# Loading the input rows of an attention and feed-forward block in four parts on two queues

## The diff under test

The rows come in four loads of two tiles (128 KB), parts 0 and 2 issued by SyncE, parts 1 and 3 by ScalarE, each with a semaphore of its own; in DRAM a partition's piece is 1 KB instead of 2 KB. VectorE waits for each part just ahead of its first statistics, and the order of statistics, aggregates and variances is shifted to fit. ScalarE waits for a part ahead of norming it. `first_heads` and `other_heads` move ahead of the statistics; `w_column` moves from before the norming of tiles 4 and 5 to after that of tiles 6 and 7, with the other column work behind it. VectorE clears three tiles of `V` instead of two, ScalarE five instead of six. The first group of warm-up matmuls has 12 instead of 14.

```diff
+CLEARED_BY_DVE = 3
-WARM_UP = [14, 2, 1, 2]
+WARM_UP = [12, 2, 1, 2]
...
-        s_x = [sem(f"s_x{i}") for i in range(2)]
+        s_x = [sem(f"s_x{i}") for i in range(len(STEPS))]
...
         def load_rows(engine, i):
-            engine.dma_start(X[:, OT * i:OT * (i + 1), :],
-                             x_in[OWN * i:OWN * (i + 1), :].rearrange("(p t) c -> p t c", p=P)).then_inc(s_x[i], 16)
+
+            half, part = divmod(STEP * i, OT)
+            engine.dma_start(X[:, STEPS[i], :],
+                             x_in[OWN * half:OWN * (half + 1), :].rearrange("(p t) c -> p t c", p=P)[:, part:part + STEP, :]
+                             ).then_inc(s_x[i], 16)
...
         def _(sp):
             load_rows(sp, 0)
+            load_rows(sp, 2)
...
             load_rows(act, 1)
+            load_rows(act, 3)
             act.wait_ge(s_zero, 2)
-            nc.scalar.copy(V[:, STEP:, :, :].rearrange("p t h v -> p (t h v)"),
-                           zero[:, :].to_broadcast([P, (TILES - STEP) * H * VW])).then_inc(s_vz, 1)
-
-            act.wait_ge(s_x[0], 16)
+            nc.scalar.copy(V[:, CLEARED_BY_DVE:, :, :].rearrange("p t h v -> p (t h v)"),
+                           zero[:, :].to_broadcast([P, (TILES - CLEARED_BY_DVE) * H * VW])).then_inc(s_vz, 1)
+
             for i, tiles in enumerate(STEPS[:OT // STEP]):
+                act.wait_ge(s_x[i], 16)
                 act.wait_ge(s_stat, i + 1)
...
-            nc.vector.memset(V[:, 0:STEP, :, :].rearrange("p t h v -> p (t h v)"), 0.0).then_inc(s_vz, 1)
+            nc.vector.memset(V[:, 0:CLEARED_BY_DVE, :, :].rearrange("p t h v -> p (t h v)"), 0.0).then_inc(s_vz, 1)
...
+            first_heads()
+            other_heads()
             dve.wait_ge(s_x[0], 16)
-            for t in (0, 1, 2):
-                statistics(t)
+            statistics(0)
+            statistics(1)
             aggregates(0)
+            dve.wait_ge(s_x[1], 16)
+            statistics(2)
+            variances(0)
             statistics(3)
-            variances(0)
-            dve.wait_ge(s_x[1], 16)
+            aggregates(1)
+            dve.wait_ge(s_x[2], 16)
             statistics(4)
-            aggregates(1)
+            variances(1)
             statistics(5)
-            variances(1)
-            statistics(6)
             aggregates(2)
             neg_mean(0)
+            dve.wait_ge(s_x[3], 16)
+            statistics(6)
+            variances(2)
             statistics(7)
-            variances(2)
             aggregates(3)
             neg_mean(1)
             variances(3)
-            first_heads()
+            norm(2)
+            norm(3)
             w_column()
-            norm(2)
-            other_heads()
             w_magnitude()
             w_first_heads()
-            norm(3)
             w_by_head()
```

## What the kernel has to compute

```python
def _layernorm(x, axis=-1, eps=1e-05):
    m = jnp.mean(x, axis=axis, keepdims=True)
    v = jnp.var(x, axis=axis, keepdims=True)
    return (x - m) / jnp.sqrt(v + eps)

def attention(inputs, rotation_params, entangle_params):      # inputs (4, 1024, 128), 16 heads of 8 channels
    x = inputs.reshape(B, T, 16, 8).transpose(0, 2, 1, 3)
    q = x * rotation_params[None, :, None, :]
    k = x * entangle_params[None, :, None, :]
    scores = jnp.einsum('bhid,bhjd->bhij', q, k) / sqrt(8)
    return merge_heads(jnp.einsum('bhij,bhjd->bhid', softmax(scores), x))

def _bitlinear(x, w_latent):
    scale = jnp.clip(jnp.mean(jnp.abs(w_latent), axis=1, keepdims=True), 1e-05, None)
    tern = jnp.clip(jnp.round(w_latent / scale), -1.0, 1.0)
    return x @ (tern * scale).T                                # the value of the straight-through form

def ffn(x, fast_b, w_fc, w_proj, u, v, gate):                  # hidden 512, rank 16
    h = _bitlinear(x, w_fc) + gate * (x @ v.T @ fast_b.T @ u.T)
    r = jnp.maximum(h, 0.0)
    return _bitlinear(r * r, w_proj)

x = x + attention(_layernorm(x), rotation, entangle)
x = x + ffn(_layernorm(x), fast_b, w_fc, w_proj, u, v, gate)
```

## The kernel as it stood

| what | before |
|---|---|
| time, median of 3 runs (lowest to highest) | 89.06 us (88.94 to 89.14) |
| profiled execution: its own time / span of the slowest core | 89.05 us / 87.3 us |
| spans of the 8 cores | 86.5 to 87.3 us |
| granted TensorE clock, all cores | 1.000 |
| busy: PE / DVE / ACT / POOL | 77.3 / 42.2 / 71.0 / 23.9 us |
| chain that ended last: PE / ACT / DMA / DVE | 45% / 40% / 5% / 4% of the span |
| load of the rows, issue to landing | 4.3 us (SyncE), 4.4 us (ScalarE) |

### Profiler output for the unedited kernel

One profiled execution on the slowest core, in us unless ns is written; L12 is line 12 of the kernel. 1 busy time (PEld: TensorE's weight loads), 2 busy tenths in 40 slices (PEclk: granted clock), 3 DMA queues, 4 the chain that ended last, 5 costly groups with the idle time before them and its releaser, 6 DMA issues.

```text
span 87.3 us, 1604 instructions; the slowest of 8 cores (86.5 to 87.3 us)
## 1 busy us (share of the span) xinstructions
PE 77.3 (89%) x631; PEld 27.9 (32%) x632; DVE 42.2 (48%) x123; ACT 71.0 (81%) x84; POOL 23.9 (27%) x40
## 2 busy tenths in 40 slices
PE   2995894999999878999999998899899989999970
PEld 1331332122222111211431311211354344668960
DVE  4268899999969700303075200030166045558460
ACT  4946705989999999998989999999999999707530
POOL 5919209990002999960000000000000000000030
PEclk9999999999999999999999999999999999999999
DMA  0766100001988989610000000000000000000003
GB/s 0 232 107 132 38 0 11 0 8 20 109 199 129 123 181 158 145 29 4 0 0 0 0 0 8 0 0 0 0 0 8 0 0 0 8 0 0 0 0 120
DMA packets 3898, 3.85 MB, mean 44 GB/s; under 512 B 1184, under 2 KB 2736, under 8 KB 3888
## 3 DMA queue, kind: packets, MB, share of 16 engines
q1 hardware_dynamic: 3744, 3.45, 21.3%
q10 hardware_dynamic: 144, 0.26, 0.8%
HBM read 1.09 MB, written 0.26 MB: 16 GB/s over the span
## 4 chain that ended last, share of the span: by engine, by line
PE 45%; ACT 40%; DMA 5%; DVE 4%; issue 2%; DVEq 0%; ACTq 0%
ACT E L447 37%; PE psum L593 17%; PE psum L513 9%; PE psum L576 5%; DMA X<-in_x 5%; PE psum L636 4%; PE psum L639 4%; ACT XN L435 2%; DVE bn L758 2%; PE psum L614 1%; PE psum L611 1%; PE psum L632 1%; DVE XT L838 1%; ACT squares L440 1%; PE psum L600 1%
## 5 line engine op out<-in xcount | busy, mean ns | idle before, releaser
L447 ACT ACTIVATE E<-psum 128x1024 f32<-128x1024 f32 (+2 forms) x64 | 57.9, 1033 | 1.7 <-PE psum L513 0.7
L593 PE MATMUL psum<-E,V 128*32 128x512 f32 (+1 forms) x320 | 33.9, 516 | 0.2 <-ACT E L447 0.2
L576 PE MATMUL psum<-QT,KT 64*128 64x512 bf16 (+1 forms) x128 | 14.7, 326 | 2.8 <-ACT E L447 2.8
L419 POOL TENSOR_TENSOR y<-projected,X 128x256 f32<-128x256 f32 x1 | 0.7, 726 | 45.1 <-ACT projected L465 45.1
L593 PEld LDWEIGHTS psum<-E,V 128*32 128x32 f32 x320 | 7.2, 108 | 15.0 <-issue 7.5
L576 PEld LDWEIGHTS psum<-QT,KT 64*128 64x128 bf16 x128 | 4.3, 94 | 21.6 <-ACT E L447 20.5
L513 PE MATMUL psum<-Q_with_shift,K 32*128 32x512 f32 x56 | 8.0, 639 | 0.4 <-ACT E L447 0.4
L474 PE MATMUL psum<-warm 128*128 128x512 bf16 x18 | 6.8, 530 | 1.6 <-DVE warm L750 1.5
L966 DVE COPY o_sb<-psum 128x256 f32<-128x256 f32 (+1 forms) x3 | 1.5, 514 | 9.0 <-PE psum L593 9.0
L1029 DVE COPY W<-psum 128x512 f32<-128x512 f32 x2 | 1.4, 692 | 9.2 <-PE psum L625 9.2
L414 POOL TENSOR_TENSOR w_above<-w_above,w_below 128x512 f32<-128x512 f32 x2 | 2.9, 1464 | 8.4 <-DVE w_below L958 8.4
(11 more groups left out here) (122 smaller groups left out, 82.9 us busy)
## 6 DMA issues: line engine op xcount, KB each, us to landing
KT<-KS SPq DMA_DIRECT2D x6, 256.0 KB, 4.7
QT<-QS SPq DMA_DIRECT2D x6, 128.0 KB, 4.4
X<-in_x ACTq DMA_DIRECT2D x1, 256.0 KB, 4.4
X<-in_x SPq DMA_DIRECT2D x1, 256.0 KB, 4.3
w_fc<-in_L_ffn_w_fc SPq DMA_DIRECT2D x1, 256.0 KB, 4.0
w_proj<-in_L_ffn_w_proj SPq DMA_DIRECT2D x1, 256.0 KB, 5.4
out<-y SPq DMA_DIRECT2D x2, 128.0 KB, 1.7
u_sb<-in_L_ffn_u SPq DMA_DIRECT2D x1, 32.0 KB, 4.4
```

The costliest lines, as they stand in the source:

```text
L447: nc.scalar.activation(E[:, at:at + banks, :].rearrange("p k n -> p (k n)"), psum[:, HALF * first:HALF * (first + banks)], ACT.Exp, bias=s ...
L576: last = nc.tensor.matmul(bank(unit_bank(n) + bk)[:, width * i:width * (i + 1)], KT[rows, x, P * jt:P * (jt + 1)], QT[rows, x, P * tiles[0 ...
L593: last = nc.tensor.matmul(o_bank[VW * h:VW * (h + 1), columns], V[:, jt, HG * g + h, :], E[:, at, width * i:width * (i + 1)], start=start, ...
```

## Measured

Run time went down by 1.1%.

| what | before | after |
|---|---|---|
| time, median (lowest to highest) of 17 runs | 89.14 us (88.94 to 89.87) | 88.30 us (87.81 to 95.59) |
| ratio after to before | | 0.989, 95% interval 0.9867 to 0.9914 |
| profiled execution: span of the slowest core | 87.3 us | 86.6 us |
| spans of the 8 cores | 86.5 to 87.3 us | 85.8 to 86.6 us |
| granted TensorE clock by core | 1.000 | 0.996 to 1.000 |

The change makes the kernel about 1.1% faster (0.8 us between the medians).

A forecast was written before the change was run, and what follows sets the result against it. The prediction took the serial opening, up to the copy of the transposed rows, to bound the kernel. Its terms, -0.75 - 0.1 + 0.15, gave -0.7 us, 89.06 to 88.4 us, with 87.9 to 89.1 us in 8 cases of 10.

The forecast's parts named there:

- Serial opening: From the start to the copy of the transposed rows at 9.95 us: nothing overlaps it, so time saved reaches the end whole.
- First parts land earlier: Row loads: parts 0 and 1, first in their queues, land 0.7 to 0.8 us earlier; statistics start at about 4.35 us.
- The last parts in time: Parts 2 and 3 land at some 5.1 to 5.3 us, letting GpSimd's four inverse deviations (2.69 us) shift sooner by as much.
- Two statistics instead of three ahead of the first aggregates: VectorE's opening: fewer statistics ahead of the first aggregates give perhaps another 0.1 us.
- Column work behind the last norming: Four small operations, partly overlapped, now between the last norming and the copy of the transposed rows: 0.15 to 0.2 us more.
- The clears and the second issues fit in idle time: In the opening, the clears and second load issues, about 0.4 us each, fit in idle time.
- The dropped warm-ups fit in idle time: In the opening, the two dropped warm-up matmuls fit in idle time; no separate size was given.

## Afterwards

### Why the prediction was right in direction and size, and which of its terms were not

**Main cause.** The kernel is 1.1% faster because the rows are loaded in four parts of 128 KB (parts 0 and 2 one behind the other on SyncE's queue, 1 and 3 on ScalarE's) instead of two of 256 KB, so that the statistics of the first tiles start while the later tiles are still under way. With nothing but the four loads and their waits put into the kernel before, the ratio was 0.988 (0.984 to 0.992), that of the whole change 0.989 (0.987 to 0.991). With the two loads and the 14 warm-ups of before put back into the changed kernel, it was 0.998 (0.995 to 1.001).

**Serial opening: right.** The prediction said that time saved ahead of the copy of the transposed rows reaches the end whole. On the slowest cores the copy started 0.71 us earlier (9.95 to 9.24), and from there to the end it was 77.35 us before and 77.36 after.

**First parts land earlier: right, and by about the forecast size on the latest core.** Forecast was 0.7 to 0.8 us, from the rate of the transfer. On the core whose rows come last, the first statistics started at 5.09 us before. They started at 3.79 in the profile of the changed kernel, but at 4.24 with the split alone in the kernel before and at 4.39 in the changed kernel with 14 warm-ups, 0.70 to 0.85 us earlier; each is one execution. In the mean of the cores it was 4.64 before and 3.62 after. In the traces of the changed kernel the first part of each queue landed ahead of its second on every core (SyncE's at 3.3 to 3.8 us, its second at 4.0 to 5.6), so it is the order within each queue that brings half of the rows forward. The Trainium skill, page "DMA: Bandwidth & Descriptors", section "Issuing engines are not separate DMA queues", says that loads started by different engines run on the same DMA engines and interleave. The traces agree: on the slowest core before, the two full loads, one of each queue, took 4.3 and 4.4 us, landing side by side.

**The last parts in time: this step failed.** The prediction let parts 2 and 3 land at 5.1 to 5.3 us and took them to be no limit, so that all of GpSimd's inverse deviations would shift forward together. On three of eight cores of the changed kernel VectorE waited for part 2, until 5.37 to 5.62 us, and these were the three cores with the latest copy of the transposed rows. On the slowest, part 2 was issued at 1.25 us and took 4.35 us; from the end of the wait to the copy it was another 3.62 us. The copy doesn't need the rows of part 2: it takes tiles 0 to 3, but the scaled mean that ScalarE needs to norm them stands behind the wait for part 2 in VectorE's queue. From the slowest core before to the slowest after, the 0.71 us is the balance of two terms: the rows that VectorE waits for last are in 0.54 us later (5.60 against 5.06), and the way from there to the copy is 1.25 us shorter (9.24 less 5.60 is 3.64; 9.95 less 5.06 is 4.89), nearly all of it, 1.23 us, ahead of that scaled mean, as the statistics of two tiles are left ahead of it instead of seven. That the sum of the prediction, 0.7 us, hit this figure is luck on such a core: its terms describe the cores that don't wait, and those gained 0.41 to 1.54 us, each by how late its rows had been.

In other executions the first part sets the end, as the prediction had it. With the split alone the latest core started its statistics at 4.24 us and its copy at 9.10, with 14 warm-ups in the changed kernel at 4.39 and 9.25, and neither waited for part 2. So two limits lie close together, 9.1 to 9.25 us either way. A run that pushed part 2 back confirms the one that the prediction left out: with a small load issued ahead of part 2, all cores waited for it until 6.34 to 6.84 us, the 3.61 us behind the wait stayed where the clock was full, and the kernel took 90.34 us, part of that from the lower clock that came with it.

**Two statistics instead of three ahead of the first aggregates, 0.1 us: nothing.** The first inverse deviation starts 0.13 us sooner behind the first statistics (1.16 us on core 0 before, 1.03 on core 5 after), but the copy doesn't: 4.86 us from first statistics to copy on the cores that wait for nothing more, in both kernels.

**Column work behind the last norming, 0.15 to 0.2 us: nothing.** The copy waits for ScalarE's squares, and starts 0.62 to 0.64 us behind their start on every core before and after, 9.32 to 9.95 and 8.60 to 9.24. In the changed kernel the last column operation ends at about the time at which the copy starts (9.32 and 9.24 us on the slowest core), before it ended 0.18 us ahead of it. So the room was used up and nothing was paid.

**The clears and the second issues fit in idle time: right on the cores that count.** On cores 0, 2 and 6 of the changed kernel the first part was in at 3.27 to 3.47 us, and VectorE began at 3.48 or 3.49, when the clears and two columns were done. None of them would have been the slowest by it.

**The dropped warm-ups fit in idle time: right for the change, but they guard the clock.** With 14 instead of 12 the changed kernel measured 0.988. With the rows landing late it is another matter: with two loads and 12 warm-ups the kernel was 0.6% slower than before, with 14 equal to it. In the first, the four cores with late rows ran at the granted clock 0.5, from some time between 7.6 and 9.5 us until some time between 11.0 and 12.9, 0.3 us more up to the first exponential. The Trainium skill, page "TensorE: Matmul & The Clock Gate", section "HAM oscillation — how this bites in real kernels", describes a TensorE that waits for a DMA and resumes at the lower clock. These runs agree in part: TensorE waits for the first normed tile, behind the landing of the rows, but on nine of the ten profiled cores that fell the transposes began at full clock, and it fell 0.5 to 2.1 us later. Nor does the length of the pause alone decide it: all seven pauses of 1.58 us and more, between the warm-ups and the first transpose, were followed by the lower clock, and of the shorter ones (the 1.48 us of the changed kernel's slowest core among them) most were not but three were, the shortest with 0.57 us and a second pause of 0.59 behind two transposes.

By kernels it is plainer. Of the profiled cores with 12 warm-ups, none of 8 fell below full clock before 14 us in the changed kernel, 4 of 8 did with two loads and 5 of 8 with part 2 pushed back, both with late rows, and 1 of 8 with the scaled mean moved ahead of the wait for part 2; with 14 warm-ups none of 32 did, in four kernels. The mean granted clock of every core over its span is on record for every execution; it was 0.981 or less on 33 of 96 cores with two loads and 12 warm-ups, on 27 of 32 with part 2 pushed back, on 7 of 88 with the scaled mean moved, on 2 of 128 in the changed kernel, and on 8 of 312 in the kernel before. In the three other kernels with 14 warm-ups (the changed one, the changed one with two loads, the split alone) it was so on 2 of 184. So 14 warm-ups make it rare and not impossible. The 2 of 128 are single cores (0.979 and 0.977) in the two executions of the changed kernel that took 88.82 and 89.02 us. The cores that fell early in the traces show 0.961 to 0.981, so these two are likely such falls; at which time they fell is not on record.

### What to carry to other kernels

Where a kernel begins with a load that everything waits for, split it in the order of use over the queues, and judge the split by the last part: when it lands, and how much work is left behind it. Where the last part is the limit, the gain is the work taken from behind its landing, less the delay of that landing; where the first part is, it is how much earlier that one lands. In an engine that works in order, look at what stands behind the wait for the last part without needing its rows. Keep small loads out from between the parts, and size the filler that keeps TensorE busy by the latest landing among the cores, not by the typical one (with rows landing at 4.9 us, 12 warm-ups, which end at about 6 us, were too few here, and 14 nearly always enough).

### What the runs showed of the hardware that was not expected

- Landing differs much between cores that do the same: SyncE's half of the input came at 4.1 to 5.1 us before; after, five cores had part 2 when VectorE came to it at some 4.8 to 5.1 us, three waited for it up to 5.6 us. The slowest of eight is what is timed.
- One load of 0.5 KB in pieces of 4 bytes, issued between two of 128 KB on one queue, made the second land at 6.3 to 6.8 us instead of at 5.6 at most. Its own issue explains 0.47 us; the rest was not taken apart. It was a matter of that queue: part 3, on ScalarE's, landed at 4.3 to 5.1 us in the same run.
- TensorE's clock can fall well after the pause: in the run with that small load, on core 4, TensorE was busy for 0.83 of the 2 us from 6 to 8, nearly all of the time from 8 on, and the lower clock came only behind 10 us. It cost that core about 1 us.
- A wait in VectorE's queue holds up work that doesn't depend on it: with the scaled mean moved ahead of the wait for part 2, each core stood 0.21 us at a wait for GpSimd that it hadn't had, the next scaled mean came 0.46 us later, and the way from first statistics to copy was 5.31 or 5.32 instead of 4.86 us.
